# A DLRM tower on one core: an order of its own for the program's end, and the transpose of step 2 one product earlier

**Profile.** How to read it: one execution, slowest core, us unless ns; L and a number is a source line. 1 busy time by engine, 2 the same in 40 slices (tenths; PEclk the granted TensorE clock), 3 DMA queues, 4 the chain that set the end, 5 groups by cost and what they waited for, 6 DMA issues and landing times.

```text
span 1171.1 us, 17388 instructions
## 1 busy us (share of the span) xinstructions
PE 1127.2 (96%) x6884; PEld 557.0 (48%) x6884; DVE 1104.5 (94%) x567; ACT 268.1 (23%) x464; POOL 945.5 (81%) x691
## 2 busy tenths in 40 slices
PE   1789999999999999999999999999999999999998
PEld 0233344363544636455464645546364453635445
DVE  0799999999999999999999999999999999999993
ACT  0012222222222222222222222222213222222211
POOL 7788888888888888888888888888888888884440
PEclk9999999999999999999999999999999999999999
DMA  3687656667665667756566775656776565676230
GB/s 104 236 268 254 200 182 204 205 224 247 218 209 152 208 210 242 247 191 193 171 214 222 247 242 170 200 174 213 240 247 213 144 207 203 227 246 210 70 73 1
DMA packets 106929, 231.99 MB, mean 198 GB/s; under 512 B 20096, under 2 KB 37776, under 8 KB 106848
## 3 DMA queue, kind: packets, MB, share of 16 engines
q1 hardware_dynamic: 53952, 160.70, 38.2%
q10 hardware_dynamic: 36512, 65.95, 20.0%
q0 software_dynamic: 16384, 4.23, 3.4%
HBM read 156.87 MB, written 8.40 MB: 141 GB/s over the span
## 4 chain that ended last, share of the span: by engine, by line
PE 87%; DVE 5%; POOL 4%; issue 2%; DMA 1%; ACT 0%; ACTq 0%; SPq 0%; DVEq 0%; POOLq 0%
PE acc L590 78%; DVE zv L414 5%; POOL emb L340 2%; PE top_ps L705 2%; PE acc L639 1%; PE top_ps L692 1%; PE top_ps L695 1%; POOL zp L354 1%; PE top_ps L679 1%; PE top_ps L666 1%; PE top_ps L713 1%; DMA rot<-x_rows 0%; ACT x_sb L498 0%; DMA emb<-tables,idx 0%; DMA x_rows<-x0t 0%
## 5 line engine op out<-in xcount | busy, mean ns | idle before, releaser
L414 DVE TENSOR_TENSOR zv<-x_ps,rot 128x2048 f32<-128x2048 f32 (+1 forms) x532 | 1087.9, 2115 | 23.3 <-PE acc L590 8.5
L590 PE MATMUL acc<-zv,w_sb 128*64 128x512 f32 x3412 | 788.3, 593 | 8.0 <-DVE zv L414 7.3
L340 POOL DMA_INDIRECT emb<-tables,idx x512 | 487.6, 952 | 140.7 <-issue 132.9
L590 PEld LDWEIGHTS acc<-zv,w_sb 128*64 128x64 f32 x3412 | 316.9, 137 | 376.3 <-issue 252.9
L354 POOL TENSOR_TENSOR zp<-rot,x_rep 128x1024 f32<-128x1024 f32 x125 | 398.6, 3189 | 39.7 <-DMA x_rep<-x_sb 25.5
L463 ACT ACTIVATE x_ps<-x_rep 128x1024 f32<-128x1024 f32 x125 | 129.0, 1032 | 339.6 <-DMA x_rep<-x_sb 175.0
L590 PE MATMUL acc<-zp,w_sb 128*64 128x512 f32 x684 | 174.8, 593 | 0.5 <-POOL zp L354 0.4
L498 ACT ACTIVATE x_sb<-acc 128x256 f32<-128x256 f32 (+1 forms) x128 | 59.4, 490 | 341.4 <-PE acc L590 341.0
L590 PE MATMUL acc<-zv,w 128*64 128x256 f32 x1024 | 119.9, 387 | 2.9 <-DVE zv L414 2.9
L590 PEld LDWEIGHTS acc<-zp,w_sb 128*64 128x64 f32 x684 | 63.4, 137 | 84.5 <-issue 63.1
L590 PEld LDWEIGHTS acc<-zv,w 128*64 128x64 f32 x1024 | 71.2, 138 | 49.8 <-DVE zv L414 10.8
(11 more groups left out here) (35 smaller groups left out, 206.2 us busy)
## 6 DMA issues: line engine op xcount, KB each, us to landing
rot<-x_rows SPq DMA_DIRECT2D x256, 512.0 KB, 8.8
x_rep<-x_sb ACTq DMA_DIRECT2D x250, 256.0 KB
quad<-x_rows SPq DMA_DIRECT2D x30, 512.0 KB, 4.0
emb<-tables,idx POOLq DMA_INDIRECT x512
x_rows<-x0t SPq DMA_DIRECT2D x122, 64.0 KB
w_sb<-w SPq DMA_DIRECT2D x2, 512.0 KB, 4.8
wt<-w_top SPq DMA_DIRECT2D x1, 512.0 KB, 6.4
x_rows<-x0t ACTq DMA_DIRECT2D x6, 64.0 KB
```

The costliest lines, as they stand in the source:

```text
L340: nc.gpsimd.indirect_dma_start(emb[s % EMBS][:, i, :], None, tables, bass.IndirectOffsetOnAxis(ap=idx[:, s, i:i + 1], axis=0)).then_inc(ga ...
L414: nc.vector.tensor_tensor(out=zv[:, n % RING, 0:tiles, :], in0=bass.AP(x_ps[slot(unit)], 0, [[STEP, P], [0, tiles], [1, STEP]]), in1=rot[s ...
L590: ins = nc.tensor.matmul(acc[bank][HID * ab:HID * ab + HID, 0:width], weights, z[:, ab * BANK + n * width:ab * BANK + (n + 1) * width], st ...
```

**Timings so far.**

| | before |
|---|---|
| median of three runs | 1173.69 us (1173.04 to 1175.54) |
| the profiled execution: its own time, and its span | 1172.86 us, 1171.1 us |
| TensorE matmul busy | 1127.2 us, 96% |
| VectorE busy | 1104.5 us, 94% |
| GpSimd busy | 945.5 us, 81% |
| ScalarE busy | 268.1 us, 23% |
| granted clock of TensorE | 1.0 |
| TensorE and VectorE busy from 300 to 500 us | 200.00 us and 198.04 us of 200 |
| TensorE busy in the last 11 us (1160 to 1171) | 6.51 us of 11 |
| at the end: h1 matmuls of block 15 | from 1162.75 to 1164.74 us |
| at the end: h2 copies of block 15 (two, ScalarE) | h2 matmuls end at 1167.95 us, y matmuls start at 1168.65 us |
| at the start: the sixteenth gather of step 0 | GpSimd's issue ends at 21.91 us, landed by 24.55 us |
| at the start: the sixteenth gather of step 2 | GpSimd's issue from 60.92 to about 61.9 us |

**Reference program.**

```python
e = jnp.stack([tbl_0[ids[:, 0]], ..., tbl_31[ids[:, 31]]], axis=1)   # B=2048, M=32, D=16
x0 = xk = e
for W in (W0, W1, W2):                                              # hk = 64
    xk = relu(einsum('bmd,bhd,mhk->bkd', x0, xk, W))
    outs.append(sum(xk, axis=2))                                     # fold over the 16 dims
h = concatenate([*outs, dense_ctx], axis=1)                          # 3*64 + 16 = 208 columns
h = maximum(h @ W_top1 + b_top1, 0)                                  # 208 -> 512
h = maximum(h @ W_top2 + b_top2, 0)                                  # 512 -> 256
y = h @ W_top3                                                       # 256 -> 1
```

**Modification.** The end of the program gets code of its own. `TURN` ends before y of block 14. ScalarE evacuates the last contraction first. The third layer's fold of block 15 is made for each step alone (16 matmuls with 64 columns in place of 8 with 128), the one of step 30 ahead of the wait for the last evacuation, into a free `acc` bank. The h1 matmuls go to four banks of `x_ps`, all parts that need only the first 128 rows of z first, then the parts that need the third layer. ScalarE copies h1 tiles 0 and 2 and h2 tile 0, VectorE h1 tiles 1 and 3 and h2 tile 1, each behind a semaphore count per tile. h2 then takes its four input tiles one by one. y of block 14 stands behind h1 of block 15, in the finished `acc` bank. `top_y` has two rows, with one output semaphore each, and the scratch for the descriptors of GpSimd's gathers goes from 8192 to 4096 bytes. Apart from this, VectorE makes the transpose of step 2 behind the last product of layer 1 of step 0, the unit (1, 0, 1) (layer, step and half, counted from 0), and not behind the first product of unit (1, 1, 0).

```diff
--- before.py
+++ after.py
@@ -162,7 +162,8 @@
             order.append(("fold01", c))
         if c > 0:
             order += [("h1", c - 1), ("h2", c - 1), ("y", c - 1)]
-    return order
+
+    return order[:order.index(("y", BLOCKS - 2))]
 
 
 TURN = {key: n for n, key in enumerate(top_order())}
@@ -220,7 +221,7 @@
         top_z = [sb("top_z_even", [P, 2, BLOCK]), sb("top_z_odd", [P, 2, BLOCK])]
         top_h1 = sb("top_h1", [P, TOP1 // P, BLOCK])
         top_h2 = sb("top_h2", [P, TOP2 // P, BLOCK])
-        top_y = sb("top_y", [1, BLOCK])
+        top_y = sb("top_y", [1, 2, BLOCK])
 
         pick = top_h1
 
@@ -244,7 +245,12 @@
         summed = [sem(f"x{n + 1}_summed") for n in range(3)]
         dense_in = [sem("dense_even_in"), sem("dense_odd_in")]
         top_written, top_read = sem("top_written"), sem("top_read")
-        y_ready, out_written = sem("y_ready"), sem("out_written")
+        out_written = [sem("out_even_written"), sem("out_odd_written")]
+        last_fold, last_z = sem("last_fold"), sem("last_z")
+        last_h1 = sem("last_h1")
+        last_h1_act, last_h1_dve, last_h2, last_h2_read = (sem("last_h1_act"), sem("last_h1_dve"), sem("last_h2"),
+                                                           sem("last_h2_read"))
+        last_y, last_y_read = sem("last_y"), sem("last_y_read")
 
         block = ctx.enter_context(nc.Block())
 
@@ -259,6 +265,13 @@
         def rows_written(s):
 
             return 64 * (s // X0TS + 1)
+
+
+        last_acc = acc[banks(2, STEPS - 1)[0]]
+        z2_ps = acc[1 - banks(2, STEPS - 1)[0]]
+        h1_ps = [x_ps[t // 2][:, t % 2 * BANK:t % 2 * BANK + BLOCK] for t in range(TOP1 // P)]
+        h2_ps = [top_ps[:, 0, :], acc[2][:, 0:BLOCK]]
+        y_ps = [last_acc[0:1, 0:BLOCK], z2_ps[0:1, 0:BLOCK]]
 
         @block.sync
         def _(sp):
@@ -328,7 +341,8 @@
                     if c >= 2:
                         sp.wait_ge(top_written, TURN["h1", c - 2] + 1)
                     load_dense(c)
-            sp.wait_ge(out_written, 16 * BLOCKS)
+            for n in range(2):
+                sp.wait_ge(out_written[n], 16 * BLOCKS // 2)
 
         @block.gpsimd
         def _(pool):
@@ -443,10 +457,19 @@
                     product(layer, s, g, i)
                     if (layer, s, g, i) == (1, 0, 0, 1):
                         transpose(1)
-                    if (layer, s, g, i) == (1, 1, 0, 0):
+                    if (layer, s, g, i) == (1, 0, 1, 3):
                         transpose(2)
                     if (layer, g) == (2, 0) and i == (2 if s == 0 else 1) and s + 3 < STEPS:
                         transpose(s + 3)
+
+
+            for t in range(1, TOP1 // P, 2):
+                dve.wait_ge(last_h1, t + 1)
+                nc.vector.tensor_scalar(top_h1[:, t, :], h1_ps[t], bt1[:, t:t + 1], 0.0, op0=ALU.add, op1=ALU.max
+                                        ).then_inc(last_h1_dve, 1)
+            dve.wait_ge(last_h2, 2)
+            nc.vector.tensor_scalar(top_h2[:, 1, :], h2_ps[1], bt2[:, 1:2], 0.0, op0=ALU.add, op1=ALU.max
+                                    ).then_inc(last_h2_read, 1)
 
         @block.scalar
         def _(act):
@@ -521,11 +544,19 @@
 
             def y_out(c):
                 act.wait_ge(top_written, TURN["y", c] + 1)
-                if c > 0:
-                    act.wait_ge(out_written, 16 * c)
-                nc.scalar.activation(top_y[0:1, :], top_ps[0:1, 0, :], ACT.Copy).then_inc(top_read, 1)
+                if c > 1:
+                    act.wait_ge(out_written[c % 2], 16 * (c // 2))
+                nc.scalar.activation(top_y[0:1, c % 2, :], top_ps[0:1, 0, :], ACT.Copy).then_inc(top_read, 1)
                 act.wait_ge(top_read, TURN["y", c] + 1)
-                act.dma_start(out[:, c * BLOCK:(c + 1) * BLOCK], top_y[0:1, :]).then_inc(out_written, 16)
+                act.dma_start(out[:, c * BLOCK:(c + 1) * BLOCK], top_y[0:1, c % 2, :]).then_inc(out_written[c % 2], 16)
+
+            def last_y_out(c):
+                n = c - (BLOCKS - 2)
+                act.wait_ge(last_y, n + 1)
+                act.wait_ge(out_written[c % 2], 16 * (c // 2))
+                nc.scalar.activation(top_y[0:1, c % 2, :], y_ps[n], ACT.Copy).then_inc(last_y_read, 1)
+                act.wait_ge(last_y_read, n + 1)
+                act.dma_start(out[:, c * BLOCK:(c + 1) * BLOCK], top_y[0:1, c % 2, :]).then_inc(out_written[c % 2], 16)
 
             act.wait_ge(fold_ready, 3)
             for n, (column, step) in enumerate(((0, DHIGH), (1, DHIGH), (0, 1), (FIELDS, 1))):
@@ -574,12 +605,17 @@
                     if s == STEPS - 1:
                         h1_out(BLOCKS - 2)
                     h2_out((s - 3) // 2)
-            y_out(BLOCKS - 2)
+
             evacuate(2, STEPS - 1)
-            fold2_out(BLOCKS - 1)
-            h1_out(BLOCKS - 1)
-            h2_out(BLOCKS - 1)
-            y_out(BLOCKS - 1)
+            act.wait_ge(last_fold, 1)
+            nc.scalar.activation(top_z[1][0:HID, 1, :], z2_ps[0:HID, 0:BLOCK], ACT.Copy).then_inc(last_z, 1)
+            for t in range(0, TOP1 // P, 2):
+                act.wait_ge(last_h1, t + 1)
+                nc.scalar.activation(top_h1[:, t, :], h1_ps[t], ACT.Relu, bias=bt1[:, t:t + 1]).then_inc(last_h1_act, 1)
+            last_y_out(BLOCKS - 2)
+            act.wait_ge(last_h2, 1)
+            nc.scalar.activation(top_h2[:, 0, :], h2_ps[0], ACT.Relu, bias=bt2[:, 0:1]).then_inc(last_h2_read, 1)
+            last_y_out(BLOCKS - 1)
 
         @block.tensor
         def _(pe):
@@ -651,9 +687,6 @@
 
             def block_columns(layer, c, d):
 
-                if c == BLOCKS - 1 and layer == 2:
-                    return bass.AP(xs[2], d * SQUARE, [[STEPS_PER_BLOCK * BANK, P], [BANK, STEPS_PER_BLOCK],
-                                                       [RUN, ROWS_HI], [1, SQUARE]])
                 return xsum[layer][:, :, d * SQUARE:(d + 1) * SQUARE]
 
             def top_fold01(c):
@@ -669,16 +702,36 @@
 
             def top_fold2(c):
 
-                if c == BLOCKS - 1:
-                    pe.wait_ge(evacuated, GROUP[2, 2 * c + 1] + 1)
-                else:
-                    pe.wait_ge(summed[2], c + 1)
+                pe.wait_ge(summed[2], c + 1)
                 pe.wait_ge(top_read, TURN["fold2", c])
-                dims = DLOW if c == BLOCKS - 1 else DLOW // 2
-                for d in range(dims):
+                for d in range(DLOW // 2):
                     ins = nc.tensor.matmul(top_ps[0:HID, 2, :], fold[:, :], block_columns(2, c, d),
-                                           start=d == 0, stop=d == dims - 1)
+                                           start=d == 0, stop=d == DLOW // 2 - 1)
                 ins.then_inc(top_written, 1)
+
+            def last_fold2(n):
+
+                for d in range(DLOW):
+                    ins = nc.tensor.matmul(z2_ps[0:HID, n * STEP_B:(n + 1) * STEP_B], fold[:, :],
+                                           bass.AP(xs[2], n * BANK + d * SQUARE, [[STEPS_PER_BLOCK * BANK, P],
+                                                                                  [RUN, ROWS_HI], [1, SQUARE]]),
+                                           start=d == 0, stop=d == DLOW - 1)
+                return ins
+
+            def last_h1_part(t, first):
+
+                for half in range(2):
+                    weights = wt1[:, 0, :] if first else wt1[0:REST + DIM, 1, :]
+                    z = top_z[1][:, 0, :] if first else top_z[1][0:REST + DIM, 1, :]
+                    ins = nc.tensor.matmul(h1_ps[t][HID * half:HID * half + HID, :], top_half(weights, t, half), z,
+                                           start=first, stop=not first)
+                return ins
+
+            def last_y_mm(n):
+                for u in range(TOP2 // P):
+                    ins = nc.tensor.matmul(y_ps[n], wt3[:, u, :], top_h2[:, u, :], start=(u == 0),
+                                           stop=(u == TOP2 // P - 1))
+                ins.then_inc(last_y, 1)
 
             def top_half(weights, t, half):
 
@@ -758,11 +811,29 @@
                         top_y_mm((s - 3) // 2)
                 if end == ops:
                     vec_tiles(layer, s, g, ops - 1)
-            top_y_mm(BLOCKS - 2)
-            top_fold2(BLOCKS - 1)
-            top_h1_mm(BLOCKS - 1)
-            top_h2_mm(BLOCKS - 1)
-            top_y_mm(BLOCKS - 1)
+
+            pe.wait_ge(evacuated, GROUP[2, STEPS - 2] + 1)
+            last_fold2(0)
+            pe.wait_ge(evacuated, GROUP[2, STEPS - 1] + 1)
+            last_fold2(1).then_inc(last_fold, 1)
+            for t in range(TOP1 // P):
+                last_h1_part(t, True)
+            pe.wait_ge(dense_in[1], 16 * loads(BLOCKS - 1))
+            pe.wait_ge(last_z, 1)
+            for t in range(TOP1 // P):
+                last_h1_part(t, False).then_inc(last_h1, 1)
+            pe.wait_ge(top_read, TURN["h2", BLOCKS - 2] + 1)
+            last_y_mm(0)
+            for t in range(TOP1 // P):
```

(11 more changed lines are left out.)

**Outcome.** Change in run time: -0.31%.

| | before | after |
|---|---|---|
| median | 1173.19 us (1173.04 to 1175.54, 7 runs) | 1170.35 us (1169.28 to 1170.78, 7 runs) |
| ratio after / before | | 0.9969, 95% interval 0.996 to 0.9979 |
| the profiled execution: own time, span | 1172.86, 1171.1 us | 1170.46, 1168.7 us |
| last contraction ends (in the span) | 1158.51 us | 1159.71 us |
| last y copy starts | 1169.29 us | 1166.84 us |

The kernel is faster by 0.31%: 3.6 us by the ratio (0.0031 x 1173.2), 2.5 to 4.7 us by its interval. The two medians differ by 2.84 us and the two means (1173.62 and 1170.14 us) by 3.48 us, both inside that interval. The stretch at the end is 3.65 us shorter. In this one pair of profiles the spans differ by only 2.4 us, because the profiled execution of after ended its last contraction 1.2 us later.

A forecast was written before the change was run, and what follows sets the result against it. TensorE was taken as the bound through the middle, untouched by the change. Savings of 3.1 us at the end and about 0.5 us at the start, together 3.6 us, gave 1170.1 us, range 1168.8 to 1171.4.

The forecast's parts named there:

- the end: From the last contraction (1158.51 us) to the last y copy: serial work becomes paced by TensorE, ending 3.1 us earlier.
- y of block 14, its copy and store issue, up to the evacuation: At the end: y of block 14 (0.54 us) fills the wait for the last h1 copies.
- evacuation and third layer's fold: At the end: the fold of step 30 covers the evacuation (0.61 us); both folds were taken as 2.2 us.
- z copy and h1 matmuls: At the end: the copy of z hides behind the first h1 parts, and h1 keeps 1.99 us.
- h1 copies, up to h2: At the end: these copies run on two engines while h1 is computed; y of block 14 fills the remaining wait.
- h2 matmuls: At the end, after y of block 14: h2 keeps its 1.99 us.
- h2 copies, up to y: At the end: one h2 copy in place of two costs 0.35 us in place of 0.70.
- y, up to its copy: Last term of the end: y takes 0.61 us, bringing the end to about 1166.2 us.
- the start: Before VectorE's product at 66.39 us: the transpose of step 2 (0.63 us) fits in 2.11 us idle, gaining about 0.5.
- saturated: After the moved transpose: TensorE is fully busy from then on, so nothing later takes back VectorE's 0.5 us.
- landing like that of step 0 2.6 us later, is there at 64.5: At the start: step 2's last gather, issued by 61.9 us, lands at 64.5, just as the product before ends.
- The way to a slower kernel: GpSimd's gathers before the first transpose: 1.64 us each in place of 1.25, total about 1176 us; slower given 0.03.

**Why the prediction was right, and where it missed.**

**The main cause is the end, as forecast.** The forecast was that the serial end would become a stretch in which TensorE alone sets the pace. Before, the last matmuls and the copies between them stood one after the other; now TensorE has other work while a copy runs, up to the last h2 copy and y. Measured, the time from the last contraction to the last y copy fell from 10.78 to 7.13 us, 3.65 us. By the ratio of the times (0.9969, 0.996 to 0.9979) the kernel became 3.6 us faster; the medians, 1173.19 and 1170.35 us, differ by 2.8. With the new end alone, the transpose left at its old place, the kernel took 1170.22 us and the end 7.13 us. With only the transpose moved, or only the scratch made smaller, it took 1174.24 and 1173.67 us beside 1173.8 us for the kernel before, and the end 10.78 us in both. So the gain comes with the new end.

**The terms of the end.** The forecast took 3.1 us there, 0.55 too little:

| | before | forecast | measured |
|---|---|---|---|
| y of block 14, its copy and store issue, up to the evacuation | 1.18 | 0.54 (y alone) | 0.53 |
| evacuation and third layer's fold | 2.63 | 2.2 | 1.81 |
| z copy and h1 matmuls | 2.42 | 1.99 | 1.81 |
| h1 copies, up to h2 | 1.22 | 0 | 0 |
| h2 matmuls | 1.99 | 1.99 | 1.92 |
| h2 copies, up to y | 0.70 | 0.35 | 0.43 |
| y, up to its copy | 0.64 | 0.61 | 0.63 |

Mis-sized was above all the fold. It was priced at 1.98 us, called the least that streaming needs, plus a charge for twice as many weight loads; 16 matmuls with 64 columns took 1.81 us, less than the 8 with 128 columns (1.98, or 1.90 in the kernel with the fold in one piece). The 1.98 us were not streaming alone: that fold began after a wait, its first record took 0.32 us and the following ones came 0.11 us apart. Without a wait ahead of them the 32 records of the new fold come 57 ns apart. The Trainium skill, "TensorE: Matmul & The Clock Gate", section "LDWEIGHTS (loading the stationary operand)", counts the load of weights by their columns, P / 1.2 ns; 64 columns make an estimate of 53 ns, which has room in those 57 ns. The h1 matmuls (1.99 before, 1.81 after) were mis-sized in the same way: before, after a wait, their first four records took 0.44 us and every later four 0.22.

**What hides the copies.** With the fold in one piece the end took 7.89 us, 0.76 more: the fold of step 30, when it is made early, covers the evacuation. With y of block 14 moved away from behind h1 and h2 waiting for all h1 tiles, it took 8.07 us against 7.19 us with the same copies on ScalarE. Of these 0.88 us TensorE stood 0.68 waiting for the last h1 copy, which is hidden when it has y of block 14 to do behind h1 and waits tile by tile; these two were not parted. VectorE's help, though, is worth 0.06 us (7.19 us without it, 7.13 with). The forecast said that one h2 copy in place of two saves 0.35 us. Measured are 0.27 (0.70 to 0.43), and 0.21 of it remains with both copies on ScalarE, since the first copy starts when its own tile is done.

**The step that failed is the start.** It said: the moved transpose gives VectorE 0.5 us, "which nothing later takes back as TensorE is saturated from then on". The first half came true: the transpose vanished into idle time. The second did not. Moved alone it gave a ratio of 0.9999 (0.999 to 1.0008), which by itself leaves room for 0.5 us either way. Eight profiles tell it more finely, by two times that leave the spread of the start out: from the first product of layer 1 to the transpose of step 3, and to the end of the last contraction.

| transpose of step 2 | to the transpose of step 3, us | wait for a tile on the way, us | to the end of the last contraction, us |
|---|---|---|---|
| old place: before, new end alone, small scratch alone | 53.12, 53.11, 53.12 | 0, 0, 0 | 1117.20, 1116.83, 1116.95 |
| moved: after, moved alone, all copies by ScalarE, no cover behind h1, fold in one piece | 53.29, 53.55, 52.59, 54.20, 54.87 | 0.60, 0.87, 0, 1.30, 2.08 | 1117.05, 1117.67, 1116.98, 1117.89, 1118.68 |

Four times a wait of 0.6 to 2.1 us took back all of the gain and more. With the move alone, the first load of a rotated tile of step 2 went out 1.85 us earlier than before (71.92 against 73.77 us), but SyncE's issues of the second and third took 1.98 and 1.60 us in place of 0.61 and 0.60. The fourth, the one that VectorE waited for, went out at 76.22 against 75.91 and landed at 85.8 against 84.7. So the early start was lost ahead of the fourth load. The DMA engines are busy for a share of 0.99 from 74 to 90 us in the kernel before (352 GB/s). The Trainium skill, "DMA: Bandwidth & Descriptors", section "Specifications", gives about 358 GB/s for HBM per core; the 352 GB/s agree with it only roughly, since the copies of `x_rep`, inside SBUF, are among them, and a stretch of 4 us in the same profile shows 391. Why the issues stretch and the load takes longer is not shown. One candidate is the next `x_rep` load, which ScalarE issues at 76.38 in place of 78.55 us when the transpose is moved (the load of `quad` ahead of it lands earlier too) and which shares the engines just then. It can't be the cause alone: in the profile with all copies on ScalarE it goes out at 75.65, and VectorE has no wait.

Once, in that profile, the gain reached the transpose of step 3 whole (52.59 us), and even there nothing of it was left at the last contraction: 1116.98 us lie among the three times of the old place. TensorE had waited 0.80 us for products of GpSimd between 100 and 200 us (0.37 before), and VectorE then waited 0.56 us for TensorE at 274 us (0.43 before). That the lead went there is read from this one profile and not shown by a run of its own. The losses do last: with waits of 0.87, 1.30 and 2.08 us the last contraction ends 0.5 to 1.5 us later than at the slowest of the old place. So "saturated" also named the wrong stretch. TensorE is at 100% only from 200 us on; between 68 and 100 us it is busy 29.10 of 32 us.

A smaller slip in the same step: "landing like that of step 0 2.6 us later, is there at 64.5" (said of the last gather of step 2) read the fifteenth gather for the sixteenth. The sixteenth was issued at 22.21 and had landed at 24.55, 2.34 us later; that of step 2 was issued at 62.17, which by the same time gives 64.51, the same number. Beside running loads it took 3.90 us in the profile after and 3.38 with the move alone. It still fitted in the idle time (the wait before the transpose was 1.23 and 1.38 us, inside the 2.11 before the change).

**The way to a slower kernel** that the forecast named, GpSimd waiting for a smaller descriptor scratch, did not show: with only the scratch made smaller the gathers stayed 1.25 us apart and the kernel took 1173.67 us.

**Why the total came so near.** 1170.1 was forecast and 1170.35 measured. That is in part luck: the 0.55 us too little at the end stood against the 0.5 us that the start did not give. The base moved as well, from 1173.69 us (three executions, from which the forecast counted down) to 1173.19 (seven).

**What to carry to other kernels.**

At the end of a program nothing else fills the waits, so every copy between dependent matmuls counts in full; order the last work so that TensorE always has an independent piece (another block's layer, the half of the input that is already there) for the time of one copy, and signal per tile. Try that before a second engine for the copies: here the order and the tiles gave 3.6 us and the second engine 0.06. An engine's idle time that is filled early pays only if the loads behind it can follow, and only as long as no other engine sets the pace next; where the DMA engines are at a share of 0.99, ask which transfer will now be the late one.

**What the runs showed of the hardware that was not expected.**

- Sixteen float32 matmuls with 64 columns each took 1.81 us, and eight with 128 columns 1.98 and 1.90 us with the same weights, of which 0.32 us went by up to the first record, after a wait. At the steady pace 16 records would take about 1.77 us ((1.98 - 0.32) / 15 x 16, an estimate), against 1.81 us for the 32: here twice as many weight loads cost next to nothing.
- With the DMA engines at a share near 0.99 the loads of 512 KB in the kernel before took 7.7 to 13.6 us from issue to landing, against 3.95 us for the first load of the same size, at the start. SyncE's issue of one stretched from 0.6 us to as much as 1.98 us (with only the transpose moved).
- The start spreads: the first product of layer 1 stood between 41.19 and 44.34 us in eight profiles, by how long the first loads of rotated tiles and indices took. One profile of a pair can so hide or feign 1 to 3 us; the length of a stretch told here what the spans did not.
- The executions of the kernel before spread from 1172.89 to 1176.07 us, so an effect of 0.5 us could be read only from the profiles' stretches.
